# A graph layer on one core: which four edge groups TensorE gathers, and which two the row loads bring

## What was changed

`NEAR`, the groups that TensorE gathers, becomes 130, 150, 170 and 188 in place of 186 to 189. `FAR`, the groups whose rows come by small loads, becomes 192 and 193 in place of 190 and 191, so that these loads are spread over two more groups. GpSimd's list has 178 groups, as before; it now holds 186, 187, 189, 190 and 191 and no longer 130, 150, 170, 192 and 193. The TensorE tiles are worked on in the same groups as before, in the same turns; the other lines only adapt the indexing.

```diff
--- before.py
+++ after.py
@@ -73,7 +73,7 @@
 RAW_LOOPS = 3
 P1_PEELED = Q_LOOPS + RAW_LOOPS
 MLP_CHUNK = N // (P1_LOOPS + 1)
-FAR = tuple(range(NG - BODY - 2, NG - BODY))
+FAR = (NG - 4, NG - 3)
 FAR_T = len(FAR) * TPG
 FAR_BY_ACT = 88
 BACKLOG = 110
@@ -82,7 +82,7 @@
 
 
 NN = -(-N // P)
-NEAR = tuple(range(FAR[0] - 4, FAR[0]))
+NEAR = (130, 150, 170, 188)
 NEAR_T = len(NEAR) * TPG
 PART_AT, PART_GAP, PART_B = 67, 3, 5
 PARTS = -(-NN // PART_B)
@@ -90,7 +90,7 @@
 HOTS = NN // HOT_B
 HOT_BUFS = 4
 NEAR_AT, NEAR_GAP = 106, 5
-HOT_TURNS = (2, 2, 2, 1, 0)
+HOT_TURNS = (2, 2, 2, 1)
 
 
 W_GATHER, W_SCALES, W_DIAG = (8, 4), 9, 2
@@ -383,15 +383,15 @@
         def near_turns(g):
 
             tile, turn = divmod(g - NEAR_AT, NEAR_GAP)
-            if not 0 <= tile < NEAR_T:
+            if not 0 <= tile < NEAR_T or turn >= len(HOT_TURNS):
                 return []
             first = tile * HOTS + sum(HOT_TURNS[:turn])
             return list(range(first, first + HOT_TURNS[turn]))
 
-        def near_tile(g, turn):
-
-            tile, at_turn = divmod(g - NEAR_AT, NEAR_GAP)
-            return [tile] if 0 <= tile < NEAR_T and at_turn == turn % NEAR_GAP else []
+        def near_tile(g):
+
+            tile, turn = divmod(g - NEAR_AT, NEAR_GAP)
+            return [tile] if 0 <= tile < NEAR_T and turn == 0 else []
 
         def hot_at(n):
 
@@ -604,7 +604,7 @@
                         rows = p_table[c * PART_B * P:min((c + 1) * PART_B, NN) * P, :]
                         sp.dma_start(stage(c), rows.rearrange("(b p) c -> p b c", p=P)).then_inc(
                             stage_in[c], 16)
-                    for tile in near_tile(g + 3, 0):
+                    for tile in near_tile(g + 3):
                         if tile % TPG == 0:
                             k = tile // TPG
                             sp.wait_ge(low_made, PARTS)
@@ -837,7 +837,7 @@
                     for c in part_step(g, 2):
                         act.wait_ge(high_off, c + 1)
                         nc.scalar.copy(parts[:, part_blocks(c), 1, :], stage(c)).then_inc(mid_made, 1)
-                    for tile in near_tile(g + 2, 0):
+                    for tile in near_tile(g + 2):
                         if tile % TPG == 0:
                             k = tile // TPG
                             act.wait_ge(near_src_in[k % 2], 16 * (k // 2) + 16)
@@ -1269,8 +1269,9 @@
                     g, n = num(i, j), tiles(i, j) * C
                     dve.wait_ge(pre_summed, g + 1)
                     if g in NEAR:
-                        dve.wait_ge(near_made, (g - NEAR[0] + 1) * TPG)
-                        rows = near[:, (g - NEAR[0]) * (TPG * C):(g - NEAR[0] + 1) * (TPG * C)]
+                        n_near = NEAR.index(g)
+                        dve.wait_ge(near_made, (n_near + 1) * TPG)
+                        rows = near[:, n_near * (TPG * C):(n_near + 1) * (TPG * C)]
                     elif g in FAR:
                         dve.wait_ge(far_in[g - FAR[0]], 16 * P * TPG)
                         rows = far[:, (g - FAR[0]) * (TPG * C):(g - FAR[0] + 1) * (TPG * C)]
@@ -1316,7 +1317,7 @@
 
                 def near_sum(g):
 
-                    for tile in near_tile(g, -1):
+                    for tile in near_tile(g - len(HOT_TURNS)):
                         dve.wait_ge(near_used, (tile + 1) * HOTS)
                         V.tensor_reduce(near[:, tile * C:(tile + 1) * C],
                                         pb[:, 1, 0:3 * C].rearrange("p (s c) -> p c s", s=3), AX, ALU.add).then_inc(
@@ -1451,7 +1452,7 @@
         "x_nodes": x_pad.reshape(NB, P, C).transpose(1, 0, 2),
         "x_t": x.T,
         "src_cols": src_pad.reshape(IDX_W, TILE).T,
-        "src_near": src[NEAR[0] * GROUP:(NEAR[-1] + 1) * GROUP].reshape(len(NEAR), GROUP),
+        "src_near": _np.stack([src[g * GROUP:(g + 1) * GROUP] for g in NEAR]),
         "dst_cols": dst_pad.reshape(NTILES, TILE).T,
         "dst_rows": dst_far.reshape(ROWS, ROW_F),
         "row_bases": row_bases,
```

## The computation

```python
def _mlp(h, W, b, gamma, beta):
    h = jax.nn.relu(h @ W + b)
    mu = jnp.mean(h, axis=0)
    var = jnp.mean(jnp.square(h - mu), axis=0)
    return gamma * (h - mu) * jax.lax.rsqrt(var + EPS) + beta
node_feat = _mlp(x, W_node, b_node, g_node, beta_node)
edge_feat = _mlp(edge_attr, W_edge, b_edge, g_edge, beta_edge)
row, col = (edge_index[0], edge_index[1])        # source, destination
message = jnp.concatenate([x[row], x[col], edge_feat], axis=1)
message = _mlp(message, W_msg, b_msg, g_msg, beta_msg)
agg = jax.ops.segment_sum(message, col, num_segments=node_feat.shape[0])
return agg + node_feat
# outside: h = relu(layernorm(x)); result x + layer(h, ...)
```

## The kernel as it stood

| | |
|---|---|
| time before, median of 3 | 987.33 us (987.07 to 987.55) |
| the profiled execution | 988.53 us, its span 986.7 us |
| busy in the span | TensorE 784.3 us, GpSimd 718.4, VectorE 660.2, ScalarE 380.3 |
| gathers of `p_table` by GpSimd (L643) | 710, mean 947 ns, 672.5 us |
| matmuls of the TensorE gather (L1002) | 784, mean 293 ns, 115.8 us |

### Profiler output for the unedited kernel

How to read it: one execution, slowest core, us unless ns; L and a number is a source line. 1 busy time by engine, 2 the same in 40 slices (tenths; PEclk the granted TensorE clock), 3 DMA queues, 4 the chain that set the end, 5 groups by cost and what they waited for, 6 DMA issues and landing times.

```text
span 986.7 us, 21883 instructions
## 1 busy us (share of the span) xinstructions
PE 784.3 (79%) x4822; PEld 624.5 (63%) x4822; DVE 660.2 (67%) x1590; ACT 380.3 (39%) x648; POOL 718.4 (73%) x762
## 2 busy tenths in 40 slices
PE   2735786676258998998888889999999999788898
PEld 2604562222157987887777777777777777666684
DVE  8677878878745655555677756676767666555555
ACT  3833696666323433333444432222222222222140
POOL 6777777777777777777777777777777777777750
PEclk9957795656569999999999999999999999999999
DMA  9575533333633333333444333333333333223223
GB/s 302 137 283 151 128 74 79 76 76 79 168 74 74 77 75 74 77 74 85 103 95 98 84 84 66 66 77 69 61 79 63 64 64 77 61 59 65 57 49 98
DMA packets 102660, 91.30 MB, mean 93 GB/s; under 512 B 73637, under 2 KB 78389, under 8 KB 102408
## 3 DMA queue, kind: packets, MB, share of 16 engines
q1 hardware_dynamic: 76144, 51.04, 19.7%
q0 software_dynamic: 24256, 37.31, 18.5%
q10 hardware_dynamic: 2136, 1.62, 0.6%
HBM read 72.00 MB, written 14.54 MB: 88 GB/s over the span
## 4 chain that ended last, share of the span: by engine, by line
PE 44%; issue 14%; DVE 10%; SPq 8%; POOL 7%; ACTq 6%; ACT 6%; DMA 5%; DVEq 1%; POOLq 0%
PE pd L990 18%; PE pc L979 11%; POOL ring L643 7%; PE pb L1002 6%; ACTq L824 4%; SPq L538 4%; DVE ring L1333 3%; PE pc L877 3%; PE pa L965 2%; SPq L524 2%; DMA big_a<-zeros 2%; ACT r_sb L800 2%; PE pa L919 1%; DMA ring<-p_table,src_idx 1%; DMA xs<-x_stack 1%
## 5 line engine op out<-in xcount | busy, mean ns | idle before, releaser
L643 POOL DMA_INDIRECT ring<-p_table,src_idx x710 | 672.5, 947 | 216.7 <-issue 203.0
L990 PE MATMUL pd<-hm 128*97 128x193 f32 x1564 | 293.2, 330 | 1.7 <-ACT hm L810 1.4
L979 PEld LDWEIGHTS pc<-w3q,r_sb 128*128 128x128 f32 x1564 | 203.0, 194 | 92.3 <-issue 40.6
L979 PE MATMUL pc<-w3q,r_sb 128*128 128x96 f32 x1564 | 210.2, 278 | 52.2 <-ACT r_sb L800 29.2
L990 PEld LDWEIGHTS pd<-hm 128*97 128x97 f32 x1564 | 246.1, 166 | 6.1 <-ACT hm L810 1.8
L800 ACT ACTIVATE r_sb<-pa 128x512 f32<-128x512 f32 x196 | 116.7, 596 | 273.6 <-issue 157.7
L810 ACT ACTIVATE hm<-pc 128x384 f32<-128x384 f32 x196 | 96.2, 491 | 184.5 <-DVE pc L1280 172.5
L1280 DVE TENSOR_TENSOR pc<-pc,ring 128x384 f32<-128x384 f32 x194 | 108.7, 560 | 73.9 <-PE pc L979 34.2
L1286 DVE TENSOR_TENSOR gram<-gram,pd 97x97 f32<-97x97 f32 x196 | 50.1, 256 | 148.1 <-PE pd L990 143.6
L1183 DVE BATCH_NORM_STATS2 edge_st<-r_sb 96x512 f32 (+1 forms) x196 | 121.4, 675 | 35.6 <-ACT r_sb L762 34.2
L1002 PE MATMUL pb<-ring 128*128 128x288 bf16 x784 | 115.8, 293 | 25.4 <-DVE ring L1333 25.4
(11 more groups left out here) (125 smaller groups left out, 474.2 us busy)
## 6 DMA issues: line engine op xcount, KB each, us to landing
w3q<-q_table SPq DMA_DIRECT2D x782, 11.2 KB
ring<-p_table,src_idx POOLq DMA_INDIRECT x710
ln_buf<-p_table ACTq DMA_DIRECT2D x704, 0.4 KB
xs<-x_stack SPq DMA_DIRECT2D x98, 72.0 KB
x_stack<-ring SPq DMA_DIRECT2D x6, 980.0 KB, 5.8
xs<-x_stack SPq DMA_DIRECT2D x98, 60.0 KB
ln_buf<-p_table SPq DMA_DIRECT2D x320, 0.4 KB
ring<-in_x_nodes SPq DMA_DIRECT2D x5, 480.0 KB, 9.0
```

Source lines behind the costliest of these rows:

```text
L643: nc.gpsimd.indirect_dma_start(out=ring[:, tile * C:(tile + 1) * C], out_offset=None, in_=table, in_offset=bass.IndirectOffsetOnAxis(ap=id ...
L979: last = nc.tensor.matmul(pc[:, j % 2, t * C:(t + 1) * C], r_sb[:, j % 2, t * TILE:(t + 1) * TILE], w3q[:, j, t, :], start=True, stop=True)
L990: last = nc.tensor.matmul(pd[0:M1, j % 2, 0:HW], hm[:, j, t, WIN:HW], hm[:, j, t, :], start=(t == 0), stop=(t == n - 1))
```

## Expected

Near the end, GpSimd's gathers (5.0 us per group of four) and TensorE with VectorE (4.2) were taken as the bounds. From 987.3 us, 8.6 go for group 191's earlier window sum and 1.7 return for a clock dip: 980.4, range 977.8 to 984.0.

## Timing with the edit

New time over old: 0.9918, so faster.

The kernel after takes 979.47 us, the median of four runs (977.90 to 980.65), against 987.44 us before (987.07 to 987.87) on the same chip: 0.9918 of the time, with a 95% interval of 0.9901 to 0.9935. The profiled execution took 980.65 us, its span 978.9 us.

The account below looks back on a forecast made before the run.

Parts of the forecast that it names:

- The main cause: Before group 185, GpSimd needs 5.0 us per group of four, TensorE and VectorE 4.2; three groups leave its list ahead of 171.
- GpSimd was to let group 191 go at 948.0: Group 191, third from the end of GpSimd's list: last gather starts at 945.33, so its add comes at 948.0.
- the 1.3 us that were added: Group 191: distance from its add at 948.0 to its window sum at 949.3.
- The 8.6 us of this term: Near the end: group 191's window sum at 949.3 in place of 957.88, so 8.6 us go.
- By the engines' pace group 185 was to be reached at 923: Group 185's add: 838.62 + 20 x 4.2 = 923 by the other engines, about 923 by GpSimd as well.
- the start: The 838.62 us, from the trace of the kernel before, from which 20 groups at 4.2 us were counted to group 185.
- One fall of the clock: TensorE has 2.4 us of work in each 5 us from 186 to 191; one clock dip, 1.7 us, charged to the last groups.
- the sum: The forecast time: 987.3 - 8.6 + 1.7 = 980.4 us.
- The strongest way to the other side: Low clock after 25 us of half-idle TensorE lasts through the last five groups: 12 us more, about 991 us; slower 0.04.

## Afterwards

### Why the prediction was right in its result, and which steps missed

The forecast was 980.4 us (977.8 to 984.0); measured are 979.47 us, 8.0 us below the kernel before where 6.9 were forecast.

The main cause held. In the kernel before, VectorE's adds waited for GpSimd from about group 162 to group 185: 27.2 us of idle time in 16 waits between 800 and 965 us. Of these 24 adds, 20 start 2.6 to 2.9 us behind the start of GpSimd's last gather of their group, 5.0 us apart, as here:

```profile
872.89 0.57 DVE L1280 TENSOR_TENSOR pc<-pc,ring 128x384 f32<-128x384 f32 x1 [1.61 <-POOLq L672]
...
877.96 0.57 DVE L1280 TENSOR_TENSOR pc<-pc,ring 128x384 f32<-128x384 f32 x1 [1.72 <-POOLq L672]
```

After the change there is no such wait; the add of 185, at 928.82, comes 10.9 us behind the last gather of its group:

```profile
917.88 0.94 POOL L643 DMA_INDIRECT ring<-p_table,src_idx  x1 [0.31 <-issue]
...
928.82 0.56 DVE L1281 TENSOR_TENSOR pc<-pc,ring 128x384 f32<-128x384 f32 x1
```

The way from group 105 to 185 takes 335.4 us in place of 352.3. With GpSimd put ahead by leaving out the gathers of groups 130, 150 and 170 (whose adds then take old rows), and nothing else moved, the kernel before took 971.9 us against 987.9, and in its trace the add of 185 came 15.2 us sooner (922.75 against 937.96), where three groups at 5.0 us make 15.0. So it is GpSimd's lateness, at 5.0 us a group against 4.2 for the other engines, that cost the time, and not the six groups in a row at the end. The change got about half of these 15.9 us: in its profiled execution the engines came to group 105 5.75 us later than in that one (593.45 against 587.70, cause open), and groups 187 to 190 took 2.4 us more.

Point by point ("far rows" are those of the two groups in `FAR`, brought by small loads):

- GpSimd was to let group 191 go at 948.0, so that its window sum starts at 949.3. The sum started at 949.85, but for another reason. GpSimd's list ran a little faster in this execution (last gather at 950.33, before 952.84), and 191's rows were there by about 945.5. The add came at 947.69 because the other engines were no sooner. That this is within 0.3 us of the 948.0 is luck: two limits of different origin happened to lie side by side. The sum follows the add by 2.2 us in both kernels, not by the 1.3 us that were added; 1.3 us is the distance at group 185 before (937.96 to 939.23). The 8.6 us of this term came out as 8.0.
- By the engines' pace group 185 was to be reached at 923: it was 928.82. The pace was right (21.2 us for five groups, 21.1 forecast), although the stretch that it was read from, groups 160 to 165, already held waits for GpSimd of 0.35 to 1.82 us; the start was not. This execution was 4.4 us later at the first add and 7.8 us at group 105. The step that failed is that it took the trace of before as the starting point of the engines, where in that kernel a late start is absorbed in the waiting for GpSimd: with the far rows moved alone the add of group 105 came at 593.83 in place of 585.68, and the span was 985.5 us in place of 986.7. The three other experiments reached group 105 at 587.4 to 590.2, so 585.7 was the earliest of six executions. Why they differ there is open; the kernel's lines for that stretch are the same. The two latest executions (593.5 and 593.8) are also the two whose gathers took 944 ns in place of 947, which with six executions may be chance.
- One fall of the clock, 1.7 us, was charged to the last groups: none came. The granted clock is 1.00 from 900 to 965 us. TensorE was expected to be half idle from 186 to 191, and was busy for 3.7 us or more of every five, since it was the later one. In the kernel before it had been busy for 2.83 us in the five microseconds from 940, and the clock was at 0.88 and then 0.78 (the 0.12 and 0.22 of five microseconds that are missing come to 1.7 us):

```profile
940.00:945.00 5.00, 2.83 (x17) 2.31 (x16) 1.82 (x6) 0.98 (x2) 3.78 (x5) 0.88 0.32 61
...
943.11 1.45 PE L979 MATMUL pc<-w3q,r_sb 128*128 128x96 f32 x8 [2.17 <-ACT r_sb L800]
```

The second line shows that this gap was no wait for GpSimd: TensorE waited for ScalarE's ReLU, which in the chain that ended last stood behind row loads (from 938.76 to 942.46). The Trainium skill ("TensorE: Matmul & The Clock Gate", Part 1, "What's actually happening") says that the throttled clock is the default state and that activity releases it; these two traces agree, with 0.78 behind the gap and 1.00 where TensorE stayed busier. This is not the whole of it: in the kernel after with GpSimd's gathers of groups 100, 110 and 120 left out, TensorE was busy for only 2.80 us from 930 to 935, and the clock stayed at 1.00. Why it fell in the one case and not in the other is open.
- The far rows had no price in the sum. They have one: moved alone they made the kernel 0.15% slower (0.06 to 0.25%), since ScalarE goes on issuing row loads in groups 186 and 187, and the groups 187 to 190 take 10.2 us in place of the 7.8 measured where the loads end with 185. With TensorE's groups moved alone the kernel took 977.4 us, 0.9898 of the time before, against 0.9918 for the whole change; these two intervals overlap, so it is the run with the far rows alone that carries this point.

The missed terms had opposite signs: 1.7 us not paid for the clock, 0.6 us lost on the 8.6.

Whether GpSimd still ends some executions of the kernel after is open: with those three more groups left out of its list the kernel took 0.9900 of the time before (0.9879 to 0.9920), which overlaps with the 0.9918 (0.9901 to 0.9935) of the change.

The strongest way to the other side, a low clock through the last five groups, did not come about, as the clock of 1.00 shows.

### What to carry to other kernels

Where one engine feeds another at a steady pace, write down for each of the last groups when the feeder can release it and when the consumers can reach it, and take the later one: a change of order that takes work off the feeder's list ahead of its late stretch pays only until the other engines are the later ones. A start taken from a trace in which the feeder binds is not a safe start for the consumers, because that kernel hides how late they are. Issues of small loads on an engine that also computes had a price here in the groups where nothing else was slower (2.4 us in three groups); end them before such a stretch.

### What the runs showed of the hardware

- GpSimd's gathers follow one another at a steady pace that differs a little between executions: 947 ns each (median) with the last start at 952.84 us in the trace of the kernel before, 944 ns and 950.33 us in that of the kernel after, whose first gather of the table started 0.7 us earlier. Over 710 gathers that is about 1.8 us at the end. Of six executions, four show 947 ns and two 944.
- From the start of a group's last gather to the add that waited for it, it is 2.5 to 2.9 us in most cases (935.32 to 937.96 in the kernel before; 950.50 to 953.12 with TensorE's groups moved alone); groups 180 and 167 of the kernel before took 3.9 and 5.2 us. The Trainium skill ("DMA: Bandwidth & Descriptors", "Anatomy of one DMA — SWDGE (gpsimd) path") gives 2.0 us and bytes / 436e3 for one DMA; for 128 rows of 384 bytes that makes an estimate of 2.1 us. In the chain of the kernel with TensorE's groups moved alone the transfers took 2.38 to 2.48 us, and the last one of all 3.21, so the figure of the Trainium skill is somewhat low here.
- In these traces GpSimd's issuing runs far ahead of what is recorded as executed. In program order of the kernel before, the notice for group 185 stands behind the issue of group 194's gathers; the add of 185 came at 937.96, and the first of 194's gathers is recorded at 946.58, 8.6 us later. A notice that stands three groups later in the program was therefore not late.
